# Calls of five engines reordered, first-layer weights loaded apart, eight unread products added

## The diff under test

The first layer's two weights are loaded apart from the second layer's: Wi[0] on SyncE's queue, and Wd[0] on ScalarE's queue as its first DMA. The second layer's weights, w1 and its copy w10 of the first row go to ScalarE's queue, the two broadcast loads of wos1 from GpSimd's to SyncE's. TensorE gets two stretches of four products of ones that nothing reads. The calls of GpSimd, ScalarE, VectorE and TensorE are put in another order, early and late; no other computation is added or removed. The diff is shown up to the first of the late part; there the calls of all four engines are moved by a few places in the same way. In it, spread_inputs also waits on wdi1_here in place of wdi_here, for the same count.

```diff
             load_x(sp, 0, 0)
-            for k, w in enumerate((Wd, Wi)):
-                sp.dma_start(wdi[:, :, k, :], w.rearrange("l d n -> d l n")).then_inc(wdi_here, 16)
+            sp.dma_start(wdi[:, 0, 1, :], Wi[0]).then_inc(wdi_here, 16)
             load_x(sp, 1, 0)
...
             sp.dma_start(rows_ffn[R_B2:R_B2 + E, :], b2).then_inc(gate_rows_here, 16)
+            for w, v in enumerate((Wo, Ws)):
+                sp.dma_start(wos1[:, w, :], v[1].partition_broadcast(B)).then_inc(wos1_here, 16)
             for r, v in enumerate((bo, bs, bo, bs)):
                 sp.dma_start(bobs[r:r + 1, :], v[1:2, :]).then_inc(bobs_here, 16)
-            for i, w in ((0, w1), (2, w3), (1, w2)):
+            for i, w in ((2, w3), (1, w2)):
                 sp.dma_start(wf[:, i, :, :], w.rearrange("e d o -> d e o")).then_inc(w_here[i], 16)
-                if i == 0:
-                    sp.dma_start(w10[:, :, :], w1[:, 0, :].partition_broadcast(P)).then_inc(w10_here, 16)
             sp.dma_start(b3r[:, 0, :], b3.partition_broadcast(3)).then_inc(b3_here, 16)
...
-            for w, v in enumerate((Wo, Ws)):
-                pool.dma_start(wos1[:, w, :], v[1].partition_broadcast(B)).then_inc(wos1_here, 16)
             pool.memset(bob16[:, :], 0.0).then_inc(bob_step, 1)
 
             def spread_inputs():
-                pool.wait_ge(wdi_here, 32)
+                pool.wait_ge(wdi1_here, 32)
...
             selections(0)
             expert_columns()
+            low_rows()
             middle_rows()
             thresholds()
-            low_rows()
             selections(1)
             selections(2)
             spread_inputs()
+            small_columns()
             block_parts()
-            small_columns()
-            blocks(0, 0)
             rates(0)
             gate_rows()
             rates(1)
             output_biases()
+            blocks(0, 0)
+            bias_rows()
+            blocks(0, 1)
             gate_columns()
-            blocks(0, 1)
-            bias_rows()
             blocks(1, 0)
             blocks(1, 1)
             low_weights(1, 0)
             third_biases()
+            normalise(0)
             low_weights(1, 1)
-            normalise(0)
             low_weights(1, 2)
             low_weights(1, 3)
             low_weights(2, 0)
             low_weights(2, 1)
+            normalise(1)
             low_weights(2, 2)
+            normalise(2)
...
+            act.dma_start(wdi[:, 0, 0, :], Wd[0]).then_inc(wdi_here, 16)
             load_x(act, 0, 1)
             load_x(act, 1, 1)
             act.preload_act_table_set("natural_log_exp_and_others")
             act.dma_start(wos0[0:N, :], Wo[0]).then_inc(wos_here, 16)
             act.dma_start(wos0[N:2 * N, :], Ws[0]).then_inc(wos_here, 16)
+            for k, w in enumerate((Wd, Wi)):
+                act.dma_start(wdi[:, 1, k, :], w[1]).then_inc(wdi1_here, 16)
+            act.dma_start(wf[:, 0, :, :], w1.rearrange("e d o -> d e o")).then_inc(w_here[0], 16)
+            act.dma_start(w10[:, :, :], w1[:, 0, :].partition_broadcast(P)).then_inc(w10_here, 16)
...
             turned(0, 0)
             turned(0, 1)
             centred()
+            scale1(0)
             turned(1, 0)
-            scale1(0)
             inputs_out(0)
             columns()
             turned(1, 1)
+            output_weights()
+            rate(0)
             scale1(1)
-            rate(0)
-            output_weights()
             rate(1)
             inputs_out(1)
+            exponential(0, 0)
             rate(2)
-            exponential(0, 0)
             logarithm(0, 0)
+            exponential(0, 1)
             composites(0)
-            exponential(0, 1)
             logarithm(0, 1)
+            composites(1)
             decays(0, 0)
-            composites(1)
+            composites(2)
             decays(0, 1)
...
+            scaled(zd, 0, 0, zd_done)
             scaled(zi, 1, 0, zi_done)
-            scaled(zd, 0, 0, zd_done)
             lower(0, 0)
             scaled(zd, 0, 1, zd_done)
-            scaled(zi, 1, 1, zi_done)
             lower(0, 1)
             deltas(0, 0)
+            scaled(zi, 1, 1, zi_done)
+            drives(0, 0)
             constants()
-            drives(0, 0)
+            deltas(0, 1)
             ffn_columns()
-            deltas(0, 1)
+            drives(0, 1)
             scan(0, 0)
-            drives(0, 1)
             scan(0, 1)
             first_less(0)
...
+            def fill(n):
+
+                pe.wait_ge(warmed, 1)
+                for _ in range(n):
+                    pe.matmul(bank[1][:, 0:P], ones16[:, :], ones16[:, :], start=True, stop=True)
+
+            def fill_later(n):
+                pe.wait_ge(xT_done, 2)
+                for _ in range(n):
+                    pe.matmul(bank[3][:, 0:P], ones16[:, :], ones16[:, :], start=True, stop=True)
...
             turn(0, 0)
             turn(0, 1)
             centred()
+            fill(4)
             turn(1, 0)
             inputs1(0)
+            columns()
             turn(1, 1)
-            columns()
+            output_weights()
             scales1(0)
-            output_weights()
             inputs1(1)
             scales1(1)
             composites()
             constants()
             ffn_columns()
             proj_tokens(2)
+            fill_later(4)
             proj_tokens(1)
-            proj_bias(2)
             proj_bias(1)
             part(ZD2, 0, 0, z2d_mm)
+            proj_bias(2)
             last_inputs()
             part(ZD2, 1, 0, z2d_mm)
             part(ZI2, 0, 1, z2i_mm)
+            second_biases()
+            part(ZI2, 1, 1, z2i_mm)
             proj_tokens(0)
-            part(ZI2, 1, 1, z2i_mm)
-            second_biases()
             proj_bias(0)
             proj_tokens(3)
...
             second_layer(2)
             first_layer(4)
             second_layer(3)
             first_layer(5)
             weights_transposed(0)
+            first_layer(6)
+            first_layer(7)
+            gates(1)
+            weights_spread(0)
             second_layer(4)
-            first_layer(6)
-            weights_spread(0)
-            gates(1)
-            first_layer(7)
+            first_layer(8)
             weights_spread(1)
+            first_layer(9)
             second_layer(5)
             weights_spread(2)
             third_layer(0)
-            first_layer(8)
+            first_layer(10)
             weights_spread(3)
+            first_layer(11)
             third_layer(1)
...
```

More of the change, by code:

```diff
@@ L194, in program @@
                              "gate_rows_done", "mid_done", "thr_done", "sel_done"))
+        wdi1_here = sem("wdi1_here")
         warmed, b2w3_out, b3_sum = sem("warmed"), sem("b2w3_out"), sem("b3_sum")
@@ L513, in _ @@
             low_weights(2, 1)
+            normalise(1)
             low_weights(2, 2)
+            normalise(2)
             low_weights(2, 3)
-            normalise(1)
-            normalise(2)
             normalise(3)
@@ L704, in _ @@
             turned(1, 1)
+            output_weights()
+            rate(0)
             scale1(1)
-            rate(0)
-            output_weights()
             rate(1)
             inputs_out(1)
+            exponential(0, 0)
             rate(2)
-            exponential(0, 0)
             logarithm(0, 0)
+            exponential(0, 1)
             composites(0)
-            exponential(0, 1)
             logarithm(0, 1)
+            composites(1)
             decays(0, 0)
-            composites(1)
+            composites(2)
             decays(0, 1)
-            composites(2)
             composites(3)
@@ L743, in _ @@
             first_high(0)
+            keep(3)
             rstd_of(2)
             first_high(1)
-            keep(3)
+            second_whole(0)
+            first_high(2)
+            normalise(2)
             gate_exps(0)
             rstd_of(3)
-            first_high(2)
-            second_whole(0)
+            first_high(3)
             second_whole(1)
-            first_high(3)
             high(1)
-            second_whole(2)
             first_high(4)
-            normalise(2)
+            normalise(3)
             first_high(5)
             weight_rows(0)
-            normalise(3)
+            first_high(6)
+            second_whole(2)
+            first_high(7)
             second_whole(3)
             second_high(0)
-            first_high(6)
+            first_high(8)
+            gate_exps(1)
             second_high(1)
-            first_high(7)
-            gate_exps(1)
+            first_high(9)
             second_high(2)
-            first_high(8)
+            first_high(10)
             second_high(3)
-            first_high(9)
-            second_high(4)
-            first_high(10)
             first_high(11)
             first_high(12)
+            first_high(13)
             weight_rows(1)
-            first_high(13)
+            second_high(4)
             first_high(14)
@@ L786, in _ @@
```

(150 more changed lines are left out.)

## The computation

```python
def scan_layer(x, Wd, bd, Wi, bi, A_log, Wo, bo):
    delta = softplus(x @ Wd + bd)
    u = x @ Wi + bi
    decay = exp(-delta * softplus(A_log))
    h[t] = decay[t] * h[t - 1] + delta[t] * u[t]
    return h @ Wo + bo, h[-1]

hidden = layernorm(x)
for l in range(2):
    hidden, state = scan_layer(hidden, Wd[l], ...)
    hidden = hidden + (state @ Ws[l] + bs[l])[:, None, :]
x = x + hidden

n = layernorm(x)
probs = softmax(n @ gate_w.T + gate_b)
for e in range(8):
    h = relu(n @ w1[e] + b1[e])
    h = relu(h @ w2[e] + b2[e])
    x = x + top2_weight[e] * (h @ w3[e] + b3[e])
```

## Where the time went without the edit

| What | Before |
|---|---|
| time, median of 3 runs | 109.93 us (109.41 to 115.23) |
| profiled execution, its own time | 109.41 us |
| its span | 107.6 us |
| TensorE busy | 99.7 us (93%) |
| VectorE busy | 82.4 us (77%) |
| ScalarE busy | 67.8 us (63%) |
| GpSimd busy | 68.5 us (64%) |
| chain that ended last | PE 61%, DVE 15%, POOL 13%, issue 7%, ACT 1% |

### Its profile

The page is one execution under the profiler, slowest core; times in us unless marked ns, Lnnn a source line. Parts: engine busy times, 40 slices in busy tenths (PEclk is TensorE's granted clock), DMA queues, the critical chain, the costliest instruction groups (busy, mean ns, idle before and its releaser), DMA issues.

```text
span 107.6 us, 2518 instructions
## 1 busy us (share of the span) xinstructions
PE 99.7 (93%) x840; PEld 59.4 (55%) x840; DVE 82.4 (77%) x220; ACT 67.8 (63%) x143; POOL 68.5 (64%) x95
## 2 busy tenths in 40 slices
PE   5939999998979999999999999999999999999970
PEld 2424673662433535357655676665676556678860
DVE  2367379999989996999989899998298797856210
ACT  3244786498389999986598427469378665824200
POOL 6988589999889133487108435437808899994440
PEclk9995899999999999999999999999999999999998
DMA  2968449400000000370008910003963998002103
GB/s 46 303 146 244 68 83 271 114 2 3 0 3 0 0 0 9 111 282 0 9 6 280 423 76 6 0 0 91 423 277 55 384 277 268 9 0 62 35 6 98
DMA packets 9528, 12.03 MB, mean 112 GB/s; under 512 B 1146, under 2 KB 8426, under 8 KB 8747
## 3 DMA queue, kind: packets, MB, share of 16 engines
q1 hardware_dynamic: 8715, 11.17, 33.2%
q10 hardware_dynamic: 640, 0.56, 1.6%
q0 software_dynamic: 160, 0.13, 0.5%
HBM read 10.75 MB, written 1.11 MB: 110 GB/s over the span
## 4 chain that ended last, share of the span: by engine, by line
PE 61%; DVE 15%; POOL 13%; issue 7%; ACT 1%; DVEq 0%; POOLq 0%
PE bank L1437 21%; PE bank L1421 5%; PE bank L1419 5%; PE bank L1418 5%; PE bank L1398 5%; PE bank L1399 5%; PE bank L1402 5%; DVE stats L945 2%; POOL sel L361 2%; PE bank L1373 2%; PE bank L1340 2%; POOL wos L335 1%; DVE l L1024 1%; PE bank L1364 1%; PE bank L1446 1%
## 5 line engine op out<-in xcount | busy, mean ns | idle before, releaser
L483 POOL TENSOR_TENSOR l<-ub,h 128x512 f16<-128x512 f32 x32 | 36.5, 1162 | 25.3 <-ACT h L695 22.6
L695 ACT ACTIVATE h<-ub 128x512 f16<-128x512 f32 x32 | 19.6, 626 | 11.4 <-DVE ub L1037 9.4
L1037 DVE SCALAR_TENSOR_TENSOR ub<-bank,nb,cwb 128x512 f32<-128x512 f32 x28 | 20.1, 745 | 5.5 <-PE bank L1421 3.8
L682 ACT ACTIVATE h<-bank 128x512 f16<-128x512 f32 x32 | 18.8, 590 | 7.5 <-PE bank L1402 5.7
L1024 DVE SCALAR_TENSOR_TENSOR l<-bank,h 128x512 f16<-128x512 f32 x32 | 21.5, 685 | 2.1 <-ACT h L682 2.1
L1437 PE MATMUL bank<-wh,h 128*128 128x128 f16 x128 | 12.4, 219 | 0.0
L1437 PE MATMUL bank<-wh,l 128*128 128x128 f16 x128 | 12.4, 219 | 0.0
L1437 PE MATMUL bank<-wl,h 128*128 128x128 f16 x128 | 12.4, 219 | 0.0
L1421 PE MATMUL bank<-l,wh 128*128 128x512 f16 x32 | 12.1, 380 | 0.1
L1402 PE MATMUL bank<-xl,wh 128*128 128x512 f16 x32 | 12.1, 379 | 0.1
L1418 PE MATMUL bank<-h,wh 128*128 128x512 f16 x32 | 12.1, 379 | 0.0
(11 more groups left out here) (178 smaller groups left out, 185.5 us busy)
## 6 DMA issues: line engine op xcount, KB each, us to landing
cwb<-cw_rows SPq DMA_DIRECT2D x6, 1024.0 KB, 5.8
wf<-in_L_ffn_w SPq DMA_DIRECT2D x3, 512.0 KB, 12.5
cwb<-cw_rows SPq DMA_DIRECT2D x2, 512.0 KB, 4.3
result<-xt SPq DMA_DIRECT2D x3, 256.0 KB, 8.2
xt<-n_L_attn_shot_embeddings ACTq DMA_DIRECT2D x2, 256.0 KB, 4.4
xt<-n_L_attn_shot_embeddings SPq DMA_DIRECT2D x2, 256.0 KB, 4.5
cwb<-in_L_ffn_w SPq DMA_DIRECT2D x1, 512.0 KB, 10.6
result<-xt SPq DMA_DIRECT2D x2, 128.0 KB, 1.9
```

Source lines behind the costliest of these rows:

```text
L483: pool.tensor_tensor(l2[:, i % RING, :], ub[:, i % RING, :], h2[:, i % RING, :], ALU.subtract).then_inc(l20_done if i < EARLY else l2_done, 1)
L682: act.activation(h1[:, i % DEPTH, :], Z1[i % 2][:, :], ACT.Relu).then_inc(h1_done, 1)
L695: act.activation(h2[:, i % RING, :], ub[:, i % RING, :], ACT.Copy).then_inc(h20_done if i < EARLY else h2_done, 1)
L1037: v.scalar_tensor_tensor(ub[:, i % RING, :], Z2[i % 2][:, :], nb2[:, e:e + 1], cwb[:, i - EARLY, :], ALU.max, ALU.mult).then_inc(u_done, 1)
```

## A guess before measuring

Bound until about 42 us by the chain from tokens over TensorE to VectorE, then by busy TensorE: 109.9 - 2.1 - 0.5 + 0.4 = 107.7, leaned down to 107.3 us for GpSimd's two dropped DMA issues; range 105.2 to 109.6 us.

## Measured

Change in run time: +6.9%.

| What | Before | After |
|---|---|---|
| time, median of 12 runs each on the same chip | 113.8 us (109.26 to 115.44) | 117.57 us (116.24 to 117.91) |
| ratio after / before | | 1.069 (95% interval 1.063 to 1.075) |
| span of the profiled execution | 107.6 us | 116.0 us |
| TensorE busy | 99.7 us | 101.4 us |
| VectorE busy | 82.4 us | 86.3 us |

The kernel is slower by 6.9%. The ratio compares undisturbed runs: all twelve of the kernel after, and the four of the kernel before at 109.26 to 110.61 us, whose other eight took 113.12 to 115.44 us, which is why its median lies above the 109.93 us given earlier.

The account below looks back on a forecast made before the run.

Parts of the forecast that it names:

- a faster early chain: Before about 42 us: the chain from the tokens over TensorE to VectorE binds the kernel, so any gain must come there.
- The second tokens come sooner, the clock holds, VectorE starts 2.0 to 2.3 us earlier: Early stretch: tokens 0.7 to 1 us sooner, input products 0.86 us and turning about 0.4 us faster at the held clock.
- What follows is nearly all serial through VectorE, so most of the gain carries: From VectorE's first scaled product to the dense part: most of the 2.0 to 2.3 us gained should carry through.
- Fewer meetings of VectorE with GpSimd, 0.5 us gained: VectorE operations such as scans, slower with GpSimd at work (1.15 against 0.69 us): 0.5 us allowed for all of them.
- 0.4 us for unread products and late gaps: Loss of some 0.4 us for TensorE's filling products and for new gaps in the dense part.
- The strongest way to be slower: ScalarE's queue fills or its weight loads delay tokens: early chain loses about 2 us, late calls open gaps; 112.3 us.

## Looking back

### Why the prediction was wrong

The forecast was 107.3 us, from a faster early chain; measured were 117.57 us, 6.9% slower. The main cause of that is one load: wos1, the second layer's output weights, landed near 17.4 us in place of before 9.26 us, and GpSimd, which works in order and waited 7.22 us for it, held behind it the small call that makes the rates of the first scan. VectorE's way from its first scaled product to its first scan grew from 4.36 to 10.94 us. With the two loads put back on GpSimd's own queue this stretch was 4.60 us and the span fell from 116.0 to 110.6 us; with only the reading call moved behind the rates, and all loads left where the change put them, it was 4.59 us and the span 109.1 us; with w10 (the first row of w1, copied to all 128 partitions) taken off ScalarE's queue, wos1 landed by 11.6 us and the span was 110.2 us. All four executions of each of the first two repairs (112.36 to 115.86 us and 110.84 to 113.43 us) lie under all twelve of the changed kernel (116.24 us and more). So the load was late mostly because of w10, which made 5.9 us of it, and it cost because of GpSimd's order. The span grew by 8.4 us: -1.83 at the start, +6.58 by this stall, +2.56 at the second scan, +0.17 and +0.92 later.

- *The second tokens come sooner, the clock holds, VectorE starts 2.0 to 2.3 us earlier.* Right in kind, and nearly in size: they were turned at 7.24 in place of 7.72 us (0.48 us sooner, where 0.7 to 1 us was forecast), the turning took 0.66 in place of 0.88 us (0.22 us gained, where about 0.4 us was forecast), the products took 1.07 in place of 1.93 us as forecast, and VectorE started 1.83 us earlier. That the unread products hold the clock is shown: without them (and wos1 on GpSimd's queue) the granted clock from 8 to 14 us fell to 0.74, and the products took 1.94 us.
- *What follows is nearly all serial through VectorE, so most of the gain carries.* This step failed. The chain goes through GpSimd as well, which makes the rates that ScalarE needs for the decays. I had counted the removal of the two DMA issues of wos1 from GpSimd as a gain and did not ask when these loads would land in their new queue, or what stands behind their reader. GpSimd's issue time was the small part, 0.91 and 0.68 us; the landing cost 6.58 us. The Trainium skill, page "DMA: Bandwidth & Descriptors", section "Issuing engines are not separate DMA queues", says that transfers started by different engines run on the same DMA engines and interleave. The trace agrees: w10 on ScalarE's queue held up wos1 on SyncE's by 5.9 us.
- *Fewer meetings of VectorE with GpSimd, 0.5 us gained.* It went the other way: +2.56 us at the second scan (0.75 to 3.32 us). It is not the order of GpSimd's calls by itself, for with the order of before and wos1 early the scan took 4.22 us. What is left is where VectorE's operations fall in time, which every shift of the loads moves; no run varied that alone. In all seven changed kernels traced, some operation of VectorE between tiles in SBUF, the on-chip memory, took two to seven times its time (in the mildest case, with the reader of wos1 later, 1.50 in place of 0.74 us). The Trainium skill, page "SBUF — State Buffer", section "Who interferes with whom", has VectorE's instructions with two SBUF inputs contend with GpSimd's that read SBUF, for a port pair that one of them holds exclusively. The trace agrees with the block (3.32 against 0.75 us). The section also says that issue order decides which of the two waits. That is open here: when the scan started at 22.74 us, a shorter GpSimd instruction (22.60 us, 0.45 us) was running, which fits; but the scan then waited for three more that started 0.28 us and more after it.
- *0.4 us for unread products and late gaps.* The late part lost 0.92 us, and with the late order of before it lost none (76.60 against 76.64 us). So the new late order gained nothing and cost about 0.9 us.
- *The strongest way to be slower: the large loads on ScalarE's queue delay the tokens or its first copy.* They delayed neither: the tokens came sooner, and ScalarE's first copy began at 5.36 us in place of 5.20, waiting for TensorE's products and not for its queue. One of them delayed a load in another queue, which the prediction had not looked at.

What stays open: why w10's transfers take 10.6 to 12.5 us wherever they are issued, and which of two meeting operations waits. The rest of +1.5 to +3.0 us in the span that each of the three repairs leaves is placed by its stretches in the traces (held operations, late biases, the late order), but no run removed all of them at once. A held operation also cost through TensorE: with wos1 early and GpSimd's order of before, TensorE waited 3.50 us for the scan, its granted clock fell to 0.54 from 20 to 26 us, and sixteen products behind it took 3.33 in place of 1.93 us; what that is worth was not measured apart. The early stretch of kernels alike in it differed by 1.98 us, so differences of that size between the repairs are no verdict on them.

### What to carry to other kernels

When a load changes its queue, ask when it will land there and not only who issues it, and look at what stands behind its first reader in that engine's order; a call that reads a late load belongs behind those on which another engine waits. An order of calls that was fitted to gaps of another engine did not hold here once the loads landed at other times; fit it after the loads are settled, and look in the trace whether the meetings are gone. Where TensorE is already busy nearly all the time, as in the dense part here, a new order of its calls had nothing to win, and this one cost 0.9 us.

### What the runs showed of the hardware

- GpSimd instructions that follow one another without a gap can hold an operation of VectorE across several of them: the scan of 0.75 us took 3.32, 3.31 and 4.22 us beside three, three and four of them and ended 0.55 or 0.56 us after the last product, in three kernels in which these stood at three different times. It is not always the whole row: in the first two GpSimd went on to a cast without a gap, and the cast took 0.58 in place of 0.18 us; and with only wos1 put back on GpSimd's queue the scan got in behind the first product (1.29 us), and the next GpSimd instruction took 0.94 in place of 0.50 us. What decides which of the two goes on is not shown.
- In the kernel before it was GpSimd that waited: beside VectorE's subtractions its products for wob took 1.52 and 1.49 us, where the same product takes 1.03 us in the runs that hold VectorE. The timeline of the kernel before:

```profile
18.67 0.67 DVE L917 TENSOR_TENSOR wf<-wf,cwb 128x512 f32<-128x512 f32 x1
18.71 1.52 POOL L400 TENSOR_TENSOR wob<-wosl,of_batch 128x512 f16<-128x512 f16 x1
...
20.51 0.74 DVE L917 TENSOR_TENSOR wf<-wf,cwb 128x512 f32<-128x512 f32 x1
20.66 1.49 POOL L400 TENSOR_TENSOR wob<-wosh,of_batch 128x512 f16<-128x512 f16 x1
```

- Four unread products of 0.39 us in all kept TensorE's granted clock at 1.00 (2.4 GHz) over a wait of 1.24 us for tokens; without them, and with a wait of 1.97 us, it averaged 0.74 from 8 to 14 us, and the products that follow took 1.94 against 1.07 us.
